# Conditioned experts: parameters on one queue, affine constants without gamma, h by ScalarE, later splits behind routing

### Which function is being tuned?

```python
mu, var = x.mean(-1, keepdims=True), x.var(-1, keepdims=True)
h = (x - mu) * rsqrt(var + 1e-05) * ln_g + ln_b
h_norm = (h - h.mean(1, keepdims=True)) * rsqrt(h.var(1, keepdims=True) + 1e-08)
se = subj_emb[subject_ids]
hyp = relu(se @ hyp_w1 + hyp_b1) @ hyp_w2 + hyp_b2
sty = relu(hyp @ sty_w1 + sty_b1) @ sty_w2 + sty_b2
gamma, beta = split(sty, 2, axis=-1)
h = h_norm * (softplus(gamma) + 1e-08)[:, None, :] + beta[:, None, :]
probs = softmax(h_flat @ router_w)              # (1024, 8)
gates, idx = top_k(probs, 2)
combine = zeros.at[n, idx].add(gates / gates.sum(-1, keepdims=True))
hid = relu(einsum('nd,edf->nef', h_flat, exp_w1) + exp_b1)
eout = einsum('nef,efd->ned', hid, exp_w2) + exp_b2
y = x + einsum('ned,ne->nd', eout, combine)
...                                             # then each group of 4 features is rotated by theta and phi
```

### What does the change do?

The first block of parameters goes onto SyncE's queue behind the tokens of sequence 0, and expert 0's weights go ahead of the tokens of sequence 1. `affine` forms its products without gamma first and multiplies by gamma at the end, with a wait after most steps; the statistics of sequence 1 move behind it. ScalarE computes both halves of `h_all` of sequence 0 and no longer rounds expert 0's weights, which GpSimd does. The split of expert 3 waits for the combine weights. TensorE's order in the opening changes, with fewer `keep_warm` products.

```diff
@@ -236,7 +236,6 @@
         rot_ready = sem("rot_ready")
         dve_step = sem("dve_step")
 
-        w_hi_by_act = sem("w_hi_by_act")
         w_hi_by_pool = sem("w_hi_by_pool")
         w_lo_ready = sem("w_lo_ready")
         z_ready = sem("z_ready")
@@ -261,9 +260,10 @@
                 sp.dma_start(w_raw[:, e, :], exp_w[e]).then_inc(w_loaded[e], 16)
 
             load_x(0)
+            sp.dma_start(packed[0:SE, 0:PACK_FIRST], params[0:SE, 0:PACK_FIRST]).then_inc(params_loaded, 16)
             sp.dma_start(packed[:, PACK_FIRST:], params[:, PACK_FIRST:]).then_inc(params2_loaded, 16)
+            load_w(0)
             load_x(1)
-            load_w(0)
             load_w(1)
             load_w(2)
             sp.dma_start(y_sum[:, :, :], x_features).then_inc(y_init, 16)
@@ -332,10 +332,7 @@
 
             def split_low(e, half):
                 cols = slice(half * FF, (half + 1) * FF)
-                if (e, half) == (0, 0):
-                    pool.wait_ge(w_hi_by_act, 1)
-                else:
-                    pool.wait_ge(w_hi_by_pool, 2 * e + half)
+                pool.wait_ge(w_hi_by_pool, 2 * e + half + 1)
                 nc.gpsimd.tensor_tensor(w_lo[e][:, cols], w_raw[:, e, cols], w_hi[e][:, cols].bitcast(F32),
                                         ALU.subtract).then_inc(w_lo_ready, 1)
 
@@ -404,10 +401,7 @@
                     .then_inc(y_added, 1)
 
 
-            pool.wait_ge(w_loaded[0], 16)
-            copy_high(0, 1)
-            split_low(0, 0)
-            split_low(0, 1)
+            split_expert(0)
             pool.wait_ge(w_loaded[1], 16)
             copy_high(1, 0)
             split_low(1, 0)
@@ -420,8 +414,8 @@
             pool.wait_ge(h_lo_ready, 1)
             nc.gpsimd.tensor_tensor(h_lo[:, 1], h_all[:, 1], h_hi[:, 1].bitcast(F32), ALU.subtract)\
                 .then_inc(h_lo_ready, 1)
+            pool.wait_ge(combine_ready, 1)
             split_expert(3)
-            pool.wait_ge(combine_ready, 1)
             split_expert(4)
             add_group(0)
             add_group(1)
@@ -446,7 +440,6 @@
         def _(act):
             act.dma_start(ids[:, :], subject_ids.rearrange("(o b) -> o b", o=1).to_broadcast([S, B]))\
                 .then_inc(subject_loaded, 16)
-            act.dma_start(packed[0:SE, 0:PACK_FIRST], params[0:SE, 0:PACK_FIRST]).then_inc(params_loaded, 16)
             nc.scalar.preload_act_table_set("natural_log_exp_and_others")
 
             def seed_ln(b):
@@ -472,10 +465,6 @@
             def affine_half(out_half, half, done):
                 nc.scalar.activation(out_half, xn_t[0][:, half, :], ACT.Identity, scale=t_s[:, 0, SCALE:SCALE + 1],
                                      bias=t_s[:, 0, BIAS:BIAS + 1]).then_inc(done, 1)
-
-            def split_high(half):
-                cols = slice(half * FF, (half + 1) * FF)
-                nc.scalar.activation(w_hi[0][:, cols], w_raw[:, 0, cols], ACT.Copy).then_inc(w_hi_by_act, 1)
 
 
             act.wait_ge(eps_ready, 2)
@@ -493,26 +482,25 @@
             act.wait_ge(subject_mm, 4)
             nc.scalar.activation(sty_1[:, :], small_ps[0:SH // 2, 6:6 + B], ACT.Relu, bias=param("sty_b1"))\
                 .then_inc(subject_act, 1)
-            act.wait_ge(w_loaded[0], 16)
-            split_high(0)
             act.wait_ge(subject_mm, 5)
             graw, braw = small_ps[:, 8:8 + B], beta_ps[:, 0:B]
             gamma_b, beta_b = param("sty_b2")[:, 0:1], param("sty_b2")[:, 1:2]
             nc.scalar.activation(soft[:, 0:B], graw, ACT.Abs, bias=gamma_b).then_inc(soft_step, 1)
+            nc.scalar.activation(soft[:, 3 * B:4 * B], graw, ACT.Relu, bias=gamma_b).then_inc(soft_step, 1)
             act.wait_ge(g_ready, 1)
             time_ln(0)
+            time_exp(0)
             act.wait_ge(soft_step, 1)
             nc.scalar.activation(soft[:, B:2 * B], soft[:, 0:B], ACT.Exp, scale=-1.0).then_inc(soft_step, 1)
-            time_exp(0)
-            nc.scalar.activation(soft[:, 3 * B:4 * B], graw, ACT.Relu, bias=gamma_b).then_inc(soft_step, 1)
-            act.wait_ge(soft_step, 2)
-            nc.scalar.activation(soft[:, 2 * B:3 * B], soft[:, B:2 * B], ACT.Ln, bias=1.0).then_inc(soft_step, 1)
             act.wait_ge(subject_mm, 6)
             nc.scalar.activation(beta[:, :], braw, ACT.Identity, bias=beta_b).then_inc(soft_step, 1)
+            act.wait_ge(soft_step, 3)
+            nc.scalar.activation(soft[:, 2 * B:3 * B], soft[:, B:2 * B], ACT.Ln, bias=1.0).then_inc(soft_step, 1)
             act.wait_ge(affine_ready, 2)
             affine_half(h_hi[:, 0, 1], 1, h_hi_ready)
             act.wait_ge(h_hi_ready, H_READY[0])
             affine_half(h_all[:, 0, 0], 0, h_ready)
+            affine_half(h_all[:, 0, 1], 1, h_ready)
             seed_ln(1)
             seed_exp(1)
 
@@ -630,22 +618,17 @@
 
                 def col(n):
                     return s[:, n:n + 1]
-                dve.wait_ge(soft_step, 4)
-                n = step(nc.vector.tensor_scalar(gamma[:, b:b + 1], soft[:, 2 * B + b:2 * B + b + 1], GAMMA_EPS,
-                                                 soft[:, 3 * B + b:3 * B + b + 1], ALU.add, ALU.add))
+                dve.wait_ge(t_seed, 2 * (b + 1))
+                settle(nc.vector.tensor_scalar(col(SQUARE), col(SEED), col(SEED), None, ALU.mult))
+                settle(nc.vector.tensor_scalar(col(FACTOR), col(SQUARE), col(HALF_VAR), 1.5, ALU.mult, ALU.add))
+                step(nc.vector.tensor_scalar(col(WIDTH), col(FACTOR), ln_g, col(SEED), ALU.mult, ALU.mult))
+                n = step(nc.vector.tensor_scalar(col(OFFSET), col(FACTOR), col(MEAN), col(SEED), ALU.mult, ALU.mult))
+                dve.wait_ge(soft_step, 5)
+                settle(nc.vector.tensor_scalar(gamma[:, b:b + 1], soft[:, 2 * B + b:2 * B + b + 1], GAMMA_EPS,
+                                               soft[:, 3 * B + b:3 * B + b + 1], ALU.add, ALU.add))
                 g = gamma[:, b:b + 1]
-                dve.wait_ge(t_seed, 2 * (b + 1))
-                n = step(nc.vector.tensor_scalar(col(SQUARE), col(SEED), col(SEED), None, ALU.mult))
-                dve.wait_ge(dve_step, n - 1)
-                step(nc.vector.tensor_scalar(col(WIDTH), g, ln_g, col(SEED), ALU.mult, ALU.mult))
-                dve.wait_ge(dve_step, n)
-                n = step(nc.vector.tensor_scalar(col(FACTOR), col(SQUARE), col(HALF_VAR), 1.5, ALU.mult, ALU.add))
-                step(nc.vector.tensor_scalar(col(OFFSET), g, col(MEAN), col(SEED), ALU.mult, ALU.mult))
-                dve.wait_ge(dve_step, n)
-                nc.vector.tensor_scalar(col(SCALE), col(WIDTH), col(FACTOR), None, ALU.mult).then_inc(affine_ready, 1)
-                dve.wait_ge(dve_step, n + 1)
-                dve.wait_ge(soft_step, 5)
-                nc.vector.tensor_scalar(col(BIAS), col(OFFSET), col(FACTOR), beta[:, b:b + 1], ALU.mult, ALU.add)\
+                nc.vector.tensor_scalar(col(SCALE), col(WIDTH), g, None, ALU.mult).then_inc(affine_ready, 1)
+                nc.vector.tensor_scalar(col(BIAS), col(OFFSET), g, beta[:, b:b + 1], ALU.mult, ALU.add)\
                     .then_inc(affine_ready, 1)
 
             def feature_masks():
@@ -684,14 +667,11 @@
             time_stats(0)
             dve.wait_ge(g_ready, 1)
             time_factors(0)
-            token_stats(1, range(2))
             affine(0)
             dve.wait_ge(affine_ready, 2)
             affine_of(h_hi[:, 0, 0], xn_t[0][:, 0, :], 0, h_hi_ready)
-            dve.wait_ge(h_hi_ready, H_READY[0])
-            affine_of(h_all[:, 0, 1], xn_t[0][:, 1, :], 0, h_ready)
-            n = token_stats(1, range(2, TT))
-            token_variances(1, n - 2)
+            n = token_stats(1, range(TT))
+            token_variances(1, n)
             split_h()
             token_rstd(1)
             normalise(1)
@@ -826,7 +806,7 @@
                         m.then_inc(xn_t_ready, 1)
 
             pe.wait_ge(zeros_ready, 1)
-            keep_warm(8, T)
+            keep_warm(7, T)
             pe.wait_ge(params_loaded, 16)
             for n in range(2):
                 pe.wait_ge(onehot_ready, n + 1)
@@ -835,21 +815,19 @@
             keep_warm(1, T)
             pe.wait_ge(subject_act, 1)
             mm(small_ps[:, 2:2 + B], param("hyp_w1"), emb_t[:, :]).then_inc(subject_mm, 1)
-            keep_warm(2, T)
+            keep_warm(1, T)
             pe.wait_ge(params2_loaded, 16)
             pe.wait_ge(subject_act, 2)
             mm(small_ps[:, 4:4 + B], param("hyp_w2"), hyp_1[:, :]).then_inc(subject_mm, 1)
             keep_warm(1, T)
-            pe.wait_ge(consts_ready, 3)
-            transpose_tokens(0, range(2))
             pe.wait_ge(subject_act, 3)
             mm(small_ps[0:SH // 2, 6:6 + B], param("sty_w1"), hyp_2[:, :]).then_inc(subject_mm, 1)
-            transpose_tokens(0, range(2, TT))
-            keep_warm(1, HALF)
+            pe.wait_ge(consts_ready, 3)
+            transpose_tokens(0, range(TT))
             pe.wait_ge(subject_act, 4)
```

(2 more changed lines are left out.)

### Where does the old version spend its time?

The page is one execution under the profiler, slowest core; times in us unless marked ns, Lnnn a source line. Parts: engine busy times, 40 slices in busy tenths (PEclk is TensorE's granted clock), DMA queues, the critical chain, the costliest instruction groups (busy, mean ns, idle before and its releaser), DMA issues.

```text
span 108.5 us, 1577 instructions
## 1 busy us (share of the span) xinstructions
PE 102.2 (94%) x456; PEld 80.4 (74%) x456; DVE 79.8 (74%) x179; ACT 81.8 (75%) x147; POOL 63.2 (58%) x95
## 2 busy tenths in 40 slices
PE   5998799979999999999999999999999999999990
PEld 2363588858868888888888888888888888888860
DVE  1489989798987589895959595959592889595730
ACT  3245679996997996969696969696979996969440
POOL 4659739739509459997899990404043889340400
DMA  3897996000000699990000000000000000000005
GB/s 88 273 370 221 421 414 263 0 6 0 0 3 12 173 270 298 418 376 20 0 0 0 0 0 3 0 0 0 6 0 0 0 0 0 0 0 3 0 0 193
DMA packets 4024, 10.40 MB, mean 96 GB/s; under 512 B 560, under 2 KB 1072, under 8 KB 4016
## 3 DMA queue, kind: packets, MB, share of 16 engines
q1 hardware_dynamic: 3824, 10.25, 26.4%
q0 software_dynamic: 64, 0.00, 0.6%
q10 hardware_dynamic: 128, 0.05, 0.2%
HBM read 9.75 MB, written 0.56 MB: 95 GB/s over the span
## 4 chain that ended last, share of the span: by engine, by line
PE 80%; DVE 13%; issue 3%; ACT 2%; DVEq 0%
PE z_ps L812 41%; PE o_all L812 38%; DVE hid_lo L755 3%; DVE rest L724 1%; DVE xn_tok L604 1%; DVE red L705 1%; PE o_all L815 1%; DVE mask L708 1%; DVE t_stats L612 1%; ACT z_ps L529 1%; ACT h_hi L473 1%; DVE stats L580 0%; DVE pick L708 0%; DVE t_s L645 0%; DVE t_s L648 0%
## 5 line engine op out<-in xcount | busy, mean ns | idle before, releaser
L755 DVE TENSOR_TENSOR hid_lo<-z_ps,hid_hi 128x512 fp32r<-128x512 f32 x64 | 43.4, 688 | 16.6 <-ACT z_ps L529 15.7
L527 ACT ACTIVATE hid_hi<-z_ps,packed 128x512 fp32r<-128x512 f32 x53 | 36.7, 693 | 12.6 <-PE z_ps L812 9.3
L529 ACT ACTIVATE z_ps<-z_ps,packed 128x512 f32<-128x512 f32 x64 | 42.1, 660 | 1.2
L403 POOL TENSOR_TENSOR y_sum<-y_sum,weighted 128x512 f32<-128x512 f32 x15 | 19.3, 1293 | 22.5 <-DVE weighted L768 22.1
L812 PE MATMUL z_ps<-h_hi,w_hi 128*128 128x512 f32 x64 | 25.2, 394 | 1.3 <-ACT h_hi L473 1.3
L812 PE MATMUL o_all<-hid_lo,w_hi 128*128 128x512 f32 x64 | 25.0, 391 | 0.6 <-DVE hid_lo L755 0.6
L812 PE MATMUL o_all<-hid_hi,w_hi 128*128 128x512 f32 x64 | 25.2, 394 | 0.0
L812 PE MATMUL z_ps<-h_hi,w_lo 128*128 128x512 f32 x64 | 24.9, 389 | 0.0
L812 PE MATMUL o_all<-hid_hi,w_lo 128*128 128x512 f32 x64 | 24.9, 389 | 0.0
L812 PE MATMUL z_ps<-h_lo,w_hi 128*128 128x512 f32 x64 | 24.6, 391 | 0.0
L339 POOL TENSOR_TENSOR w_lo<-w_raw,w_hi 128x512 fp32r<-128x512 f32 x16 | 20.6, 1289 | 1.2
(11 more groups left out here) (131 smaller groups left out, 66.1 us busy)
## 6 DMA issues: line engine op xcount, KB each, us to landing
w_raw<-exp_w_dram SPq DMA_DIRECT2D x8, 512.0 KB, 10.1
combine_all<-combine_dram SPq DMA_DIRECT2D x5, 512.0 KB, 8.5
combine_all<-combine_dram SPq DMA_DIRECT2D x6, 256.0 KB, 4.9
x_tok<-x_tokens_dram SPq DMA_DIRECT2D x2, 256.0 KB, 3.4
y_sum<-x_features_dram SPq DMA_DIRECT2D x1, 512.0 KB, 9.2
out_dram<-out_sb SPq DMA_DIRECT2D x1, 256.0 KB, 2.0
out_dram<-out_sb SPq DMA_DIRECT2D x2, 128.0 KB, 2.1
packed<-params_dram SPq DMA_DIRECT2D x1, 251.5 KB, 3.5
```

The lines of the kernel that those rows point to most:

```text
L403: nc.gpsimd.tensor_tensor(y_sum[:, b, :], y_sum[:, b, :], weighted[g % NT][:, :], ALU.add)\
L527: nc.scalar.activation(hid_hi[u % NH][:, :], z_ps[u % NZ][:, :], ACT.Relu, bias=bias)\
L529: nc.scalar.activation(z_ps[u % NZ][:, :], z_ps[u % NZ][:, :], ACT.Relu, bias=bias)\
L755: nc.vector.tensor_tensor(hid_lo[u % NH][:, :], hid, hid_hi[u % NH][:, :].bitcast(F32), ALU.subtract).then_inc(lo_ready, 1)
```

### What were the times without the change?

| | before |
|---|---|
| median of 2 runs | 112.87 us (112.07 to 113.67) |
| profiled execution, its own time | 110.28 us |
| its span in the trace | 108.5 us |
| granted TensorE clock | 1.00 |
| busy share PE / DVE / ACT / POOL | 94% / 74% / 75% / 58% |

### Faster or slower?

The kernel now needs 1.2% more time.

| | before | changed |
|---|---|---|
| median | 110.69 us, 10 executions (110.14 to 113.67) | 112.08 us, 11 executions (111.03 to 113.34) |
| profiled execution, its own time | 110.28 us | 111.88 us |
| its span | 108.5 us | 110.1 us |
| mean granted TensorE clock in it | 1.00 | 0.969 |
| busy share PE / DVE / ACT / POOL | 94% / 74% / 75% / 58% | 94% / 71% / 74% / 58% |

The ratio is 1.0123, 95% interval 1.0085 to 1.0161: the change makes the kernel 1.2% slower. The 112.87 us of before rested on two executions; the ten now known have a median of 110.69 us. The ratio leaves out executions more than 1.5% above the fastest of their own kernel (over 111.79 us before, over 112.70 us changed), and what turns out to be the cost here is itself about that large, so the medians of all executions and the number of them under 111.0 us are given beside it: 6 of 10 before, 0 of 11 changed.

The account below looks back on a forecast made before the run. TensorE sets the end; only earlier real products or gaps closed before the combine weights' transpose shorten the kernel. Terms 0.1 + 0.1 - 0.2 + 0.3 = 0.3 us gained; forecast no change within 2%, 112.5 us, range 111.2 to 113.7.

Parts of the forecast that it names:

- Fewer warming products, TensorE falls to its lower clock: Opening: four or five fewer warming products make the 12 prefill products lose about 0.22 us each, 2.6 us; chance 0.05.
- the other side: Strongest case against the forecast: low TensorE clock before the first real products, 115.2 us; chance of over 2% slower 0.05.
- Parameters that land earlier free the exponential, 0 to 0.2 us: Opening: earlier parameters may free ScalarE for the first sequence's exponential, 0 to 0.2 us more gained.
- Affine constants of the first sequence, net 0.1 us gained: Opening: 0.49 us of statistics move behind these constants, new waits cost 0.3 to 0.4 us; net gain about 0.1 us.
- The second sequence loses 0.2 us: Second sequence's constants: longer without the gain, a loss of 0.2 us where VectorE holds TensorE.
- Routing: Routing: `rest` falls from 1.34 to about 0.4 us, combine weights nearly 1 us earlier, only 0.30 us returns to TensorE.
- Experts 3 and 4 have slack when split later: After routing: the held-back splits of experts 3 and 4 have slack; no loss was entered for them.

### Why was the prediction wrong?

It forecast 0.3 us gained, which is no change beyond 2%. The kernel became 1.2% slower (ratio 1.0123, 1.0085 to 1.0161); the absolute time, 112.5 us forecast and 112.08 us measured, lies close only by luck, because the 112.87 us it started from was the median of two executions, and ten have 110.69 us.

**The main cause of the measured time is that TensorE runs at its low clock during the end of the opening and the first expert products.** Of the 1.59 us between the two traces about 1.0 us is lost there. 0.78 us of it is the prefill, the 12 products ahead of the first hidden tile, of which the first five came about every 0.43 us instead of every 0.23 us. At most 0.27 us lies ahead of them, after the clock fell at about 8.0 us: from the first relu of the subject chain to the first expert product it took 6.12 us, against 5.85 us in a run in which the clock was high up to 9.0 us. The clock fell after TensorE had stood for 1.08 us, waiting at 5.8 us for the second parameter block, with one warming product there instead of two.

**The second cause is the new order on TensorE.** The transposes of the first sequence's tokens now stand behind the third subject product, and that product waits for the second parameter block. With the new order alone in the kernel before (eight warming products kept ahead of the first block, then 1, 1 and 6 for 2, 1, a half and 8, and all transposes behind the third subject product) VectorE's statistics over time started at 7.96 us instead of 7.59 us and the first expert product came 0.37 us later, with the clock high up to about 9.0 us. In the changed kernel the late block made the chain another 0.28 us later (relu at 6.44 us against 6.16 us with the new order alone), and the normalised tokens, ready at 6.97 us, were transposed only from 7.76 us on.

That run with the new order alone took 1.0129 of the kernel before (1.0080 to 1.0177; six executions). It too lost most at the low clock, 1.50 us between the first expert product and the first hidden tile, after TensorE had stood for only 0.30 us between 5.2 and 8.6 us, a stretch it filled without a pause before. So in these executions the new order was enough for a loss of the size of the whole change.

What is not shown is the exact size. The whole new opening in the kernel before took 1.0056 of its time (1.0002 to 1.0110), the changed kernel beside the run with the new order alone 1.0050 (1.0011 to 1.0089), and the changed kernel with the old opening still 1.0080 (1.0006 to 1.0155). How long the clock is low differs from execution to execution, in the kernel before too; 3 of 23 executions of the changed kernel came under 111.0 us, 38 of 73 before. In the traces of five kernels, one of them with the old opening and no pause, the clock did not rise before about 8 us; what decides that in an execution stays open. No run isolates the rest of the change (constants, h by ScalarE, splits) with a high clock.

The Trainium skill, page TensorE: Matmul & The Clock Gate, section "What's actually happening", says that "the default state is throttled, and activity releases the throttle". The start of all eleven traces agrees: the first warming products took 0.40 to 0.45 us each on average, at the high clock they take 0.24 us. The four traces in which the granted clock falls agree too, as they fall after pauses that begin later than 4 us, of 0.30 (in sum), 0.54, 1.08 and 1.12 us, while the two traces that stay high, the kernel before and the one with only the queue changed, have no pause between 5.2 and 8.6 us. But a pause is not enough: those two stood for 1.30 and 1.29 us ahead of the first expert product, one with five warming products in the gap stood for 1.97 us there, and the clock stayed high. That the pauses between 4 and 9 us make the clock fall is therefore likely and not shown.

Point by point:

- *Fewer warming products, TensorE falls to its lower clock.* This stood in the prediction as the way to the other side, with 115.2 us, and a chance of 0.05 for over 2% slower. The lower clock is what came, in the changed kernel's trace and by the recorded mean clock in 9 of its 24 executions that have one. The mechanism was right and the size was not: all 12 products of the prefill were priced at 0.22 us each, 2.6 us, but the clock rose again after five of them, and the loss there was 0.78 us. **The step that failed is leaving this term out of the sum**, where it measured about 1.0 us, and trusting that TensorE's warming would hold, though the change both took warming products away and moved the transfer that they wait beside.
- *The new order on TensorE.* The sum has no term for the transposes that move behind the third subject product, and no reason why they should cost nothing. They cost 0.37 us up to the first expert product with the clock still high.
- *Parameters that land earlier free the exponential, 0 to 0.2 us.* The first block did land earlier: the seed exponential started at 4.99 us instead of 5.38 us. Overlooked was the second block, now issued at 1.75 us instead of 1.16 us and landing 4.67 us after that (3.5 us before); the subject chain, which sets gamma, waited for it up to 6.42 us. That is +0.43 us in the traces. With the queue alone changed it landed at 5.5 us and the kernel was not slower (ratio 0.9927, 0.9865 to 0.9989; medians of all 110.70 against 110.83 us), so this term varies from trace to trace.
- *Affine constants of the first sequence, net 0.1 us gained.* From the end of the last `time_factors` operation to h it took 1.66 us instead of 1.60 us: nothing was gained, and 0.06 us lost. In that time VectorE also waited for ScalarE's exponential, which now stands behind gamma's `Abs` and relu.
- *The second sequence loses 0.2 us.* Right in kind, under-sized: 0.36 us, and all of it reached TensorE, whose wait went from 0.62 to 0.97 us. Seven operations took 1.53 us instead of 1.17 us, because three of them that let the next one start after 0.12 us before now hold it for 0.24 or 0.25 us. The prediction had priced just this at 0.3 to 0.4 us for the first sequence (its own 0.12 and 0.20 us a step give 0.24 to 0.32 us for three or four) and then entered only 0.2 us for the second.
- *Routing.* The VectorE operation that writes `rest` beside GpSimd's split of expert 3 was to get shorter with the split held back. It fell from 1.34 to 0.22 us (about 0.4 was forecast), the combine weights came early enough, and TensorE got back 0.42 us (0.3 was forecast). This agrees with the Trainium skill, page SBUF — State Buffer, section "Who interferes with whom": a VectorE operation with two SBUF inputs and a GpSimd operation that reads SBUF block each other, and whichever starts first keeps the port; the GpSimd subtraction had started 0.03 us earlier. More came back than the wait of 0.30 us because that wait is counted from the modelled end of the product before the transpose: by the starts, the transpose came 0.68 us after that product (31.93 to 32.61 us) and now comes 0.23 us after it (34.01 to 34.24 us).
- *Experts 3 and 4 have slack when split later.* Right: the stretch after the transpose took 72.97 us against 73.01 us.

### What carries over to other kernels?

A filler product on an engine whose clock can fall is not spare work: before taking one away, or delaying a transfer that it fills the wait for, add up where the engine will stand, and put the price of the low clock into the sum, not only into the worst case. On an engine that works in order, work that is ready and is moved behind work that waits makes every engine behind it late (here 0.37 us). Where the times of one kernel scatter by more than the effect, compare how often each level occurs beside the medians, and don't trust the median of two. Terms far from the low clock (0.36 us for waited-for column operations, 0.42 us for a VectorE operation beside a GpSimd one) could be read from one trace each and came out the same in eleven.

### What did the hardware show that was not expected?

- The granted clock in the record can say 1.00 while TensorE runs at half rate: in the second trace of the changed kernel six warming products at 10.27 us took 2.74 us, 0.46 us each, in a stretch recorded at 1.00.

```profile
9.00:11.00 2.00, 2.00 (x8) 1.21 (x7) 1.70 (x7) 1.02 (x6) 1.92 (x3) 1.00 0.73 193
```

The Trainium skill, page TensorE: Matmul & The Clock Gate, section "Seeing it yourself", warns that these records have been seen to be unreliable, and this trace agrees; the spacing of equal products is the surer reading.
- The time from issue to landing of one and the same 48 KB block on ScalarE's queue was 3.3 to 3.6 us in five traces and 4.5 us in a sixth, and of the 251.5 KB block on SyncE's queue 3.1 to 4.9 us over the eleven. For the second it goes with the queue of the 48 KB block: 3.1 to 3.7 us in the six traces with that block on ScalarE's queue, 3.7 to 4.9 us, and issued 0.6 us later, in the five with it ahead on the same queue.
